# Kernel-feature contexts in pairs on the two halves of the accumulator, key sums by additions

### Which function is being tuned?

```python
def _softmax_features(x, proj, is_query):
    xn = x * d ** (-0.25)
    u = jnp.einsum('bhnd,md->bhnm', xn, proj)
    diag = 0.5 * jnp.sum(jnp.square(xn), axis=-1, keepdims=True)
    stab = jnp.max(u, axis=-1 if is_query else (-2, -1), keepdims=True)
    return proj.shape[0] ** (-0.5) * (jnp.exp(u - diag - stab) + EPS)
qkv = h.reshape(B, N, H, Dh).transpose(0, 2, 1, 3)
q_p = _softmax_features(qkv, proj, is_query=True)
k_p = _softmax_features(qkv, proj, is_query=False)
k_sum = jnp.sum(k_p, axis=-2)
d_inv = 1.0 / jnp.einsum('bhnm,bhm->bhn', q_p, k_sum)
ctx = jnp.einsum('bhnm,bhnd->bhmd', k_p, qkv)
attn = jnp.einsum('bhnm,bhmd,bhn->bhnd', q_p, ctx, d_inv)
```

### What does the change do?

The accumulator of the context has 128 partitions: even tiles of rows accumulate into partitions 0 to 63, odd ones into 64 to 127. Turning the context is now a matmul with `twin`, the identity written twice one below the other, which also adds the two halves. The column of ones goes away; the keys are summed by four VectorE additions of two tiles at a time, and TensorE sums the result over partitions against a column of ones. In the opening, `proj` loses its second half and two fills go away.

```diff
-                dve.memset(k.proj[:], 0.0).then_inc(copied, 1)
-                pool.memset(k.HV[:, :, :, DH0:DH0 + 1], 1.0).then_inc(ones, 1)
...
+        KS = room[0:PT, 0:4 * M0].rearrange("p (b i m) -> p b i m", b=2, i=2)
+        twin = room[:, 4 * M0:4 * M0 + DH0]
...
-        CTX = k.PS[0:DH0 + 1, 6, 0:M0]
+        CTX = k.PS[:, 6, 0:M0]
...
                 def context(h):
                     for t in range(NT):
-                        if t in (0, 4, 7):
-                            pe.wait_ge(s["kp"], G5 * h + {0: 3, 4: 4, 7: 5}[t])
-                        mm = pe.matmul(CTX, k.HV[:, t, h, :], KP[:, t, :], start=(t == 0), stop=(t == NT - 1))
+                        if t in (0, 4, 6):
+                            pe.wait_ge(s["kp"], G5 * h + {0: 3, 4: 4, 6: 5}[t])
+                        half = slice(DH0 * (t % 2), DH0 * (t % 2 + 1))
+                        mm = pe.matmul(CTX[half, :], k.HV[:, t, h, :], KP[:, t, :], start=(t < 2), stop=(t >= NT - 2))
                     mm.then_inc(s["ctx"], 1)
 
                 def turn_context(h):
                     pe.wait_ge(s["ct"], h + 1)
+                    pe.wait_ge(s["ks"], h + 1)
+                    pe.wait_ge(s["twin"], 2)
                     for m in range(2):
-                        mm = pe.transpose(CTXT[:, m, :], CT1[:, m * 128:(m + 1) * 128], k.ident[0:DH0 + 1, 0:DH0 + 1])
+                        pe.matmul(CTXT[:, m, 0:DH0], CT1[:, m * 128:(m + 1) * 128], twin, start=True, stop=True)
+                    for m in range(2):
+                        for i in range(2):
+                            mm = pe.matmul(CTXT[:, m, DH0:DH0 + 1], KS[:, h % 2, i, m * 128:(m + 1) * 128], k.ones[0:PT, 0:1],
+                                           start=(i == 0), stop=(i == 1))
                     mm.then_inc(s["ctT"], 1)
...
                     ins.then_inc(s["kp"], 3 if part == 0 else 1)
+                    dve.wait_ge(s["kp"], G5 * h + 3 + part)
+
+                def key_sums(h, part):
+
+                    for t in range(*((2, 4), (4, 10))[part], 2):
+                        if t == 2 and h >= 2:
+                            dve.wait_ge(s["ctT"], h - 1)
+                        if t > 2:
+                            dve.wait_ge(s["sums"], 3 * h + t // 2 - 1)
+                        ins = dve.tensor_tensor(KS[:, h % 2], KP[:, 0:2, :] if t == 2 else KS[:, h % 2], KP[:, t:t + 2, :], ALU.add)
+                        ins.then_inc(s["sums" if t < NT - 2 else "ks"], 1)
...
                             if g >= 2:
                                 keys(h, g - 2)
+                            if g == 3:
+                                key_sums(h, 0)
+                        key_sums(h, 1)
                         if h >= 1:
                             finish(h - 1)
```

More of the change, by code:

```diff
@@ L604, in opening @@
     kept = k.features_kept = [k.lasting_sem(f"features_kept{i}") for i in range(2)]
-    folds, affine, gained, rows, plain, squared, summed, ones = (
-        k.sem(f"heads_{s}") for s in ("folds", "affine", "gained", "rows", "plain", "squared", "summed", "ones"))
-    loaded, proj_turned, copied = (k.sem(f"proj_{s}") for s in ("loaded", "turned", "copied"))
+    folds, affine, gained, rows, plain, squared, summed = (
+        k.sem(f"heads_{s}") for s in ("folds", "affine", "gained", "rows", "plain", "squared", "summed"))
+    loaded, proj_turned = (k.sem(f"proj_{s}") for s in ("loaded", "turned"))
     k.edges_placed = k.lasting_sem("edges_placed")
@@ L784, in _ @@
                 dve.wait_ge(proj_turned, 1)
[L785 to L788, removed]
+                dve.tensor_copy(k.proj[:], k.PS[:, 7, 0:M0])
                 for t in range(NT - 7, NT):
@@ L890, in favor @@
     names = ("u", "max", "bias", "peak", "peakT", "top", "spread", "shift", "decay", "q", "kp", "turned", "qt", "ctx", "ct",
-             "ctT", "cx", "ot", "otT", "num", "rden", "tmp", "added", "eps")
+             "ctT", "cx", "ot", "otT", "num", "rden", "tmp", "added", "eps", "ks", "sums", "twin")
     s = {n: k.sem(f"fav_{n}") for n in names}
@@ L897, in favor @@
         QE, KP, QT = sb("fav_QE", [PT, 4, NT, M0]), sb("fav_KP", [PT, NT, M0]), sb("fav_QT", [128, 2, 2, N])
-        CT1, OT, CX, eps = sb("fav_CT", [DH0 + 1, M0]), sb("fav_OT", [DH0 + 1, N]), sb("fav_CX", [128, 2, DH0 + 1]), sb("fav_eps", [128, 1])
+        room = k.FT[:, 0, :]
+        KS = room[0:PT, 0:4 * M0].rearrange("p (b i m) -> p b i m", b=2, i=2)
+        twin = room[:, 4 * M0:4 * M0 + DH0]
+        CT1, OT, CX, eps = sb("fav_CT", [128, M0]), sb("fav_OT", [DH0 + 1, N]), sb("fav_CX", [128, 2, DH0 + 1]), sb("fav_eps", [128, 1])
         RM, NB, SK = sb("fav_RM", [PT, 4, NT]), sb("fav_NB", [PT, 4, NT]), sb("fav_SK", [PT, NT])
@@ L934, in score @@
                             mm = pe.matmul(U(score_bank(p, g, i))[:, t % 2, :], k.FT[half, p, t * PT:(t + 1) * PT],
-                                           k.proj[half, i, :], start=True, stop=True)
+                                           k.proj[half, :], start=True, stop=True)
                     mm.then_inc(s["u"], 1)
@@ L1128, in _ @@
                     dve.wait_ge(s["q"], 2 * G5 * (p + 1))
+                    if p == 0:
+                        for i in range(2):
+                            half = slice(DH0 * i, DH0 * (i + 1))
+                            dve.tensor_copy(twin[half, :], k.ident[half, half]).then_inc(s["twin"], 1)
                     for i in range(2):
@@ L2658, in program @@
                 with ExitStack() as c2:
-                    k.HV = c2.enter_context(nc.sbuf_tensor("HV", [PT, NT, HEADS0, DH0 + 1], F32))
-                    k.proj = c2.enter_context(nc.sbuf_tensor("proj", [128, 2, M0], F32))
+                    k.HV = c2.enter_context(nc.sbuf_tensor("HV", [PT, NT, HEADS0, DH0], F32))
+                    k.proj = c2.enter_context(nc.sbuf_tensor("proj", [128, M0], F32))
                     k.DG = c2.enter_context(nc.sbuf_tensor("DG", [PT, NT, HEADS0], F32))
```

### Where does the old version spend its time?

One profiled execution on the slowest core, in us unless ns is written; L12 is line 12 of the kernel. 1 busy time (PEld: TensorE's weight loads), 2 busy tenths in 40 slices (PEclk: granted clock), 3 DMA queues, 4 the chain that ended last, 5 costly groups with the idle time before them and its releaser, 6 DMA issues. The chain is left out here.

```text
span 1810.6 us, 18893 instructions
## 1 busy us (share of the span) xinstructions
PE 1598.2 (88%) x6298; PEld 973.5 (54%) x6299; DVE 946.3 (52%) x1881; ACT 664.1 (37%) x1253; POOL 360.6 (20%) x308
## 2 busy tenths in 40 slices
PE   6979999599899999399999499998888799986798
PEld 4545555356565555266665266655344366744464
DVE  7854554899983222311111467655677645566132
ACT  3455554654331111021111233424788743321121
POOL 0477777000000000144443000000000000000354
PEclk9979999799999999599999799999999999998899
DMA  6110000200303331834442831012010100055564
GB/s 180 35 36 2 2 2 2 73 1 1 85 1 102 106 102 56 259 111 128 127 131 85 235 76 50 19 54 58 28 36 8 60 8 28 29 176 189 138 173 124
DMA packets 91316, 140.98 MB, mean 78 GB/s; under 512 B 49480, under 2 KB 61756, under 8 KB 90988
## 3 DMA queue, kind: packets, MB, share of 16 engines
q1 hardware_dynamic: 53190, 92.31, 17.3%
q0 software_dynamic: 34912, 47.66, 10.1%
q10 hardware_dynamic: 3136, 0.01, 0.2%
HBM read 109.35 MB, written 34.10 MB: 79 GB/s over the span
## 5 line engine op out<-in xcount | busy, mean ns | idle before, releaser
L1590 POOL DMA_INDIRECT moe_ring<-normal_rows,LT x40 | 48.5, 1213 | 1136.5 <-DVE LT L1533 1088.6
L273 POOL DMA_INDIRECT edge_list<-KEY,EPOS x160 | 194.8, 1218 | 118.3 <-DVE EPOS L1443 59.9
L1652 PE MATMUL PS<-moe_W,moe_ring 128*125 x480 | 166.5, 498 | 3.0 <-ACT moe_ring L1714 3.0
L1674 PE MATMUL PS<-moe_W,moe_ring 128*125 x480 | 161.6, 486 | 2.1 <-ACT moe_ring L1724 2.1
L342 PE MATMUL PS<-dst_hot,src_hot 125*125 125x500 bf16 (+1 forms) x630 | 124.1, 355 | 21.0 <-DVE dst_hot L470 21.0
L827 PE MATMUL PS<-XN_layer,gcn_block 125*125 125x384 f32 x400 | 135.1, 495 | 0.0
L2291 PE MATMUL PS<-attention_P,hx 125*65 125x500 f32 (+1 forms) x240 | 101.0, 565 | 31.0 <-DVE attention_P L2179 30.9
L1772 DVE TENSOR_TENSOR moe_ring<-PS,moe_ring 125x768 f32<-125x768 f32 x40 | 38.3, 958 | 160.3 <-PE PS L1674 160.3
L1652 PEld LDWEIGHTS PS<-moe_W,moe_ring 128*125 128x125 f32 x480 | 89.0, 192 | 60.7 <-issue 8.6
L1674 PEld LDWEIGHTS PS<-moe_W,moe_ring 128*125 128x125 f32 x480 | 87.0, 188 | 57.1 <-issue 2.6
L342 PEld LDWEIGHTS PS<-dst_hot,src_hot 125*125 125x125 bf16 x630 | 84.0, 143 | 61.8 <-DVE dst_hot L470 24.5
(11 more groups left out here) (350 smaller groups left out, 2793.8 us busy)
## 6 DMA issues: line engine op xcount, KB each, us to landing
moe_W<-in_L_ffn_w_fc SPq DMA_DIRECT2D x8, 1152.0 KB, 7.6
moe_W<-in_L_ffn_w_proj SPq DMA_DIRECT2D x8, 1152.0 KB, 13.9
moe_W<-in_L_ffn_W SPq DMA_DIRECT2D x8, 1152.0 KB, 9.8
normal_rows<-moe_rt_Z SPq DMA_DIRECT2D x20, 336.0 KB
front_YG<-y_rows SPq DMA_DIRECT2D x10, 672.0 KB
attention_arms<-arms_rows SPq DMA_DIRECT2D x10, 546.9 KB
mixer_W<-in_L_mix_w_qkv SPq DMA_DIRECT2D x2, 2304.0 KB, 9.9
X<-in_x SPq DMA_DIRECT2D x5, 672.0 KB
```

What stands on the lines that cost most here:

```text
L273: pool.indirect_dma_start(out=k.edge_list, out_offset=bass.IndirectOffsetOnAxis(ap=k.EPOS[:, c:c + 1], axis=0), in_=k.KEY[:, c:c + 1], in_ ...
L1652: mm = pe.matmul(k.PS[0:PT, 2 + j % 2, 0:F0], XT[:, c, :], W1[:, bass.ds(e, 1), c, :].rearrange("p o n -> p (o n)"), start=(c == 0), stop= ...
L1674: mm = pe.matmul(k.PS[0:PT, 5 + h, 0:HALF], GT[:, c, :], W2[:, bass.ds(e, 1), c, h * HALF:(h + 1) * HALF].rearrange("p o n -> p (o n)"), s ...
```

### How fast was the old version?

| | |
|---|---|
| timed runs | 1807.06, 1809.42, 1811.11 us (median 1809.42) |
| profiled execution: own time, span | 1812.39 us, 1810.6 us |
| TensorE matmul busy | 1598.2 us (88%) |
| VectorE busy | 946.3 us (52%) |
| ScalarE busy | 664.1 us (37%) |
| GpSimd busy | 360.6 us (20%) |
| mean granted TensorE clock | 0.944 of full speed |
| stage of the change, first to last start of L962 | 135.7 to 313.5 us |
| in 195 to 225 us: TensorE, VectorE, ScalarE busy | 28.49, 18.16, 15.94 us of 30 |

### What was predicted before the run?

TensorE was taken as busy nearly throughout the kernel-feature stage, with VectorE's additions deciding through waits. About 3.6 us more four times, nothing for the first pair and 1.5 us for the last gave 16 us: 1825 us, range 1814 to 1833.

### What happened to the run time?

Slower: a run takes 1.9% more time than it did.

The kernel after takes 1842.84 us (median of 4 runs, 1838.59 to 1850.07), beside 1808.45 us before; the ratio is 1.019 (95% interval 1.0163 to 1.0217). It is slower by some 34 us, twice the 16 us of the forecast and outside its range. The profiled execution took 1841.71 us, with a span of 1839.9 us.

The account below looks back on a forecast made before the run.

Parts of the forecast that it names:

- The context shrinks to 2.4 to 2.6 us because the two halves overlap: Context matmuls on TensorE: two column halves overlap as row halves do in the scores, 2.4 to 2.6 us instead of 4.53.
- The turning costs about 1.1 us more: Turning of each context on TensorE: ten matmuls are added, about 1.1 us, judged by 1.20 us for ten at L984.
- TensorE alone would win 0.9 us per head: Kernel-feature stage, counting TensorE only: shorter context less longer turning wins some 0.9 us per head, 11 us over twelve.
- Most of the context's gain goes into waiting for the last keys, as an addition sits ahead of them: Context of each head: one VectorE addition of about 0.7 us precedes the last keys, so most of the gain goes.
- TensorE waits some 2.3 us for the maximum at each of five boundaries: Pair boundaries: VectorE ends the next pair's maximum 4.3 us after the last keys, so TensorE waits some 2.3 us, five times.
- In even heads the turning waits about 0.5 us for the sums: Turning in even heads: TensorE waits about 0.5 us for VectorE's sums of the keys.
- A pair takes about 3.6 us more, four times: Kernel-feature stage: following one pair of heads through gives about 3.6 us more, counted four times.
- The first pair adds nothing, the last 1.5 us: Ends of the kernel-feature stage: the first pair of heads adds nothing, the last 1.5 us.
- The delay is passed on in full: Stage end: VectorE's last addition at 323.63 follows the edge words, which left at 318.33, so any delay reaches the total.
- way to the other side: Kernel-feature stage: slack in the scores hides the waits, TensorE's 11 us count, edge words cap the gain at about 3 us: 1806 us.

### Why was the prediction wrong?

The main cause of the loss is the four additions of the keys on VectorE. With them left out the kernel took 1811.06 us, the time of before (ratio 1.0003); with them it took 1842.84 us. They delay TensorE in two ways, at the last keys of a head and, at the boundary to the next pair of heads, at that pair's maximum. Behind these waits TensorE's clock fell to half, which about doubles the price. The prediction had the direction and both waits, and had no term for the clock; that is why 16 us were forecast and some 34 us measured.

Point by point:

- **The context shrinks to 2.4 to 2.6 us because the two halves overlap.** It held. In the last pair, where no keys are awaited, a context of 20 matmul instructions took 2.38 us, beside 4.48 to 4.53 us before. With the first five row tiles in one half and the last five in the other it took 3.73 us there, and 4.3 to 4.4 us in the other heads. The Trainium skill, "TensorEngine Tiling (Array Packing)", section "Key Properties", says that different tiles can load weights and multiply in parallel; the trace agrees, 2.38 against 3.73 us.
- **The turning costs about 1.1 us more.** It held: 1.27 us (237.14 to 238.41) beside 0.28 us before.
- **TensorE alone would win 0.9 us per head.** It was seen only where no keys are awaited: in the last pair one attend followed the other after 12.19 us, beside 13.02 us before. Elsewhere nothing was won, even without the additions: a pair then took 32.42 us, beside 32.41 us before, taken from one pair's first attend to the next one's at full clock. The contexts that became shorter waited 8.9 us for keys in the stage, beside 2.3 us, as VectorE scales the keys right ahead of them.
- **Most of the context's gain goes into waiting for the last keys, as an addition sits ahead of them.** The wait held: 12.8 us in 14 places, beside 2.3 us before. The reason was the smaller part of it, as 8.9 us remained without any addition. With the two halves used one after the other, so without the overlap, the kernel was 6.8 us faster than with it.
- **TensorE waits some 2.3 us for the maximum at each of five boundaries.** It held, with some luck in the mean: 10.5 us in five waits. Three took 2.2 us, one 0.6 us behind a stretch at half clock, and the last 3.4 us, as no scores are left to multiply there.
- **In even heads the turning waits about 0.5 us for the sums.** It held: four waits of 0.56 us and one of 0.24 us, all gone in the kernel without the additions.
- **A pair takes about 3.6 us more, four times.** This step failed. At full clock it was nearly right: with the boundary wait filled by useless matmuls of the same length, a pair whose clock stayed at 1.00 took 36.30 us, 3.9 us more than the 32.41 of before. Of these, 2.3 us are the boundary wait (33.98 us for a pair with the maximum taken ahead of the additions) and 1.6 us the rest. But in the kernel as changed four pairs took 158.02 us from attend to attend (162.04 to 320.06), beside 129.15 us (159.67 to 288.82): 7.2 us more for each. Every duration in the sum was read at a granted clock of 1.00; after the change the clock had a mean of 0.90 from 140 to 350 us, which is some 42 us at the lower of the two levels. That is at most 21 us lost, an estimate from these figures, and the forecast was 18 us short.
- **The first pair adds nothing, the last 1.5 us.** Both missed by a little. The first attend starts 1.9 us earlier, but from there to the first boundary's attend 20.45 us pass, beside 16.22 us before, so 2.4 us are added. From the last boundary's attend to the end of the stage it is 35.70 us, beside 35.63 us.
- **The delay is passed on in full.** It held: the stage ends 31.3 us later, and nothing of weight happens behind it.

Two runs show that at the pair boundaries it is the wait that brings the clock down, and not the new kinds of matmuls. Filling the boundary wait with 11.6 us of useless matmuls made the kernel 12.7 us faster (1830.14 us, so 20 us above the kernel before, near the forecast's 16), with attends of 4.38 us behind four of the five fills, where those behind the unfilled waits took 5.4 to 6.5 us. Taking the wait away, with the maximum ahead of the last additions, made it 23.5 us faster (1819.39 us), though the wait itself was 10.5 us. The small matmuls and half-array contexts are in both, and the clock stays at 1.00 through most of the stage. In the kernel with the change alone it fell to 0.50 at 239.1 us, behind a wait of 2.2 us, and was back at 1.00 some 3.4 us later, with TensorE busy throughout. The Trainium skill, "TensorE: Matmul & The Clock Gate", section "What's actually happening", says that the throttled state is the default and that activity releases it; the trace agrees: granted levels of 0.50 and 1.00, the lower behind stretches with waits and the higher again after work without a break.

The forecast's way to the other side, in which slack hides the waits, did not come about: the one kernel without the additions gained nothing against before.

Left open: how the 9 us that remain with the maximum ahead of the additions (ratio 1.0055) divide between the waits for keys (13.2 us) and the clock, which still fell near the end of the stage. That waits for keys lower the clock is argued from their place and not shown by a run that removes them. The drops do not fall in the same places in all pairs: with no additions at all the clock still had a mean of 0.97 from 140 to 320 us, and the last head's attend took 6.11 us behind waits of 0.6 us and less, where it took 4.41 us behind the same waits before. What else decides a drop stays open.

### What carries over to other kernels?

When work moves from the busy engine to one that feeds it, look at what that second engine does just after the moved work: a 0.4 us maximum, queued behind 2.1 us of additions and a finish, made 23.5 of the 34 us. A forecast built from durations at full clock needs a second sum as soon as it puts new waits into a stretch where TensorE was busy throughout; here that sum doubled the loss. A shorter matmul chain gained nothing in the heads whose keys came more slowly than it ate them, and 0.8 us, with the longer turning counted, in the head whose keys lay ready.

### What did the runs show of the hardware?

Not expected: behind waits of 0.3 to 3.4 us, with work between them, the granted clock went from 1.00 to 0.50. Six of the twelve attends took 5.1 to 6.5 us in place of 4.4, 9.4 us more in all, and each stood behind such waits; the first of these drops came behind waits of 0.6, 0.9 and 2.2 us. Useless matmuls in the place of a wait paid here: 11.6 us of them bought 12.7 us. Ten matmuls that alternate between the two halves of the accumulator took 2.38 us, beside 3.73 us with five and five in a row.
